# Row numbers of all experts from one product of lane one-hots, ahead of the expert loop

### Which function is being tuned?

```python
B, T, C = x.shape                       # layer input, S = 2048 tokens of 256
E, K = 8, 2
C = math.ceil(1.25 * S * K / E)         # 640 places in each expert
xr = x.reshape(S, d)
probs = jax.nn.softmax(xr @ Wg, axis=-1)
gate_vals, expert_idx = jax.lax.top_k(probs, K)
flat_e = expert_idx.reshape(-1)
oh = jax.nn.one_hot(flat_e, E, dtype=jnp.int32)
pos = jnp.sum((jnp.cumsum(oh, axis=0) - 1) * oh, axis=1)
kept = pos < C                          # place of a choice in its expert
...                                     # dispatch_mask: which choice stands at (expert, place)
dispatched = xr[dispatch_mask.reshape(-1) % S].reshape(E, C, d)
h = jax.nn.relu(jnp.einsum('ecd,edf->ecf', dispatched, w1))       # w1 (8, 256, 1024)
expert_out = jnp.einsum('ecf,efd->ecd', h, w2)                    # w2 (8, 1024, 256)
...                                     # back to the tokens
out = jnp.einsum('ks,ksm->sm', combine_weights, rerouted)
# the whole
x = x + 0.5 * ffn(layernorm(x))
x = x + attention(layernorm(x))
x = x + 0.5 * ffn(layernorm(x))
```

### What was edited?

The lane of a place is its remainder by 128 and the block is its expert and row tile, 40 blocks in all. One one-hot over 128 lanes is made for each of the 32 choices (2 choices of 16 tiles), and beside it an array of facts over the 40 blocks that is zero except in the block of that choice. Then 32 products with 120 columns give the row numbers of all experts at once, ahead of the first gather; another 32 products give the weights, in the first expert's up products. The expert loop has no one-hots, no row products and no copies of row numbers any more. The gather of expert e+2 is issued ahead of the third add of expert e, GpSimd's loop is written out, and ScalarE waits at the end of each loop step for the finished adds of the expert before.

A line of "..." marks what is left out, also inside long stretches of removed lines.

```diff
+BLOCKS = EXPERTS * ROWTILES
+CHOICES = TOPK * TILES
+TO_128 = 1.5 * 2.0 ** 30
+OUTSIDE = 8192.0
...
+        lanes = sb("lanes", [P, CHOICES, P], BF16)
+        facts = sb("facts", [P, CHOICES, FACTS, BLOCKS], BF16)
+        learnt = sb("learnt", [P, FACTS, BLOCKS], F32)
+        nidx = sb("nidx", [P, 3, BLOCKS], F32)
+        row_in = sb("row_in", [P, BLOCKS], U32)
+        row_out = sb("row_out", [P, BLOCKS], U32)
+        rscale = sb("rscale", [P, BLOCKS], F32)
...
-        LEARN_AFTER = {1: (0, 1), 2: (2, 3), 3: (4,)}
-        LEARNT = 4
+        LP = 4
+        LC = CHOICES // LP
+        WEIGHTS_AFTER = 2
+        TAKEN = 2
...
             def gather(e):
-                pool.wait_ge(rows_ok, e + 1)
                 wait(pool, turned, NT * e)
                 pool.sem_inc(s_passed, 1)
                 for r in range(ROWTILES):
                     pool.indirect_dma_start(
                         out=xe[:, r, :], out_offset=None, in_=xn_dram[:, :],
-                        in_offset=bass.IndirectOffsetOnAxis(ap=row_in[:, r:r + 1], axis=0)).then_inc(xe_in[r], 16)
-            def add(e):
-                pool.wait_ge(cur_ok, 2 * (e + 1))
-                for r in range(ROWTILES):
-                    pool.wait_ge(y_ok, ROWTILES * e + r + 1)
-                    pool.sem_inc(s_passed, 1)
-                    pool.indirect_dma_start(
-                        out=acc[:, :], out_offset=bass.IndirectOffsetOnAxis(ap=row_out[:, r:r + 1], axis=0),
-                        in_=ysb[:, r, :], in_offset=None, compute_op=ALU.add).then_inc(added, 16)
+                        in_offset=bass.IndirectOffsetOnAxis(ap=row_in[:, e * ROWTILES + r:e * ROWTILES + r + 1],
+                                                            axis=0)).then_inc(xe_in[r], 16)
+            def add(e, r):
+                pool.wait_ge(y_ok, ROWTILES * e + r + 1)
+                pool.sem_inc(s_passed, 1)
+                pool.indirect_dma_start(
+                    out=acc[:, :], out_offset=bass.IndirectOffsetOnAxis(
+                        ap=row_out[:, e * ROWTILES + r:e * ROWTILES + r + 1], axis=0),
+                    in_=ysb[:, r, :], in_offset=None, compute_op=ALU.add).then_inc(added, 16)
             pool.wait_ge(s_xnout, 16 * LNG)
+            pool.wait_ge(rows_ok, 2)
             gather(0)
             gather(1)
             pool.wait_ge(s_acc, 16 * ACCS)
-            with pool.Fori(1, EXPERTS - 1) as e:
-                add(e - 1)
-                gather(e + 1)
-            add(EXPERTS - 2)
-            add(EXPERTS - 1)
+            for e in range(EXPERTS):
+                for r in range(ROWTILES):
+                    if r == TAKEN and e + 2 < EXPERTS:
+                        gather(e + 2)
+                    add(e, r)
...
-            def learn_first():
-                pe.matmul(learn[:, 0:ROWTILES * FACTS], before[:, :], zeros[:, :], start=True, stop=False,
-                          skip_group_check=True)
-                for t in range(TILES):
-                    pe.wait_ge(takes_ok, t + 1)
-                    for r in range(ROWTILES):
-                        mm = pe.matmul(learn[:, r * FACTS:r * FACTS + ROWFACTS], takes[:, t, r * P:(r + 1) * P],
...
+            def learn_facts(first, n):
+                for c in range(LP):
+                    if first == 0:
+                        pe.wait_ge(lanes_ok, c + 1)
+                        if c == 0:
+                            pe.wait_ge(facts_ok, 2)
+                    for j in range(c * LC, (c + 1) * LC):
+                        mm = pe.matmul(learn[:, first * BLOCKS:(first + n) * BLOCKS], lanes[:, j, :],
+                                       facts[:, j, first:first + n, :], start=(j == 0), stop=(j == CHOICES - 1))
                 mm.then_inc(learn_ok, 1)
-            def learn_rows(e, r):
-                if r == 0:
-                    pe.wait_ge(takes_ok, TILES * (e + 1))
-                    wait(pe, learnt_ok, e)
-                for t in range(TILES):
-                    mm = pe.matmul(learn[:, r * FACTS:(r + 1) * FACTS], takes[:, t, r * P:(r + 1) * P],
-                                   facts[:, e, t, :], start=(t == 0), stop=(t == TILES - 1))
-                if r == ROWTILES - 1:
-                    mm.then_inc(learn_ok, 1)
+            def learn_weights():
+                pe.wait_ge(facts_ok, 5)
+                pe.wait_ge(learnt_ok, 1)
+                learn_facts(ROWFACTS, FACTS - ROWFACTS)
...
-                        for r in LEARN_AFTER.get(f, ()):
-                            learn_rows(e + 1, r)
+                    if isinstance(e, int) and e == 0 and f == WEIGHTS_AFTER:
+                        learn_weights()
...
-            learn_first()
+            learn_facts(0, ROWFACTS)
             for i in range(NT):
                 turn_rows(0, i, FIRST_BANKS[i])
-            up_product(0, True)
-            def expert_step(e, more):
+            up_product(0)
+            with pe.Fori(1, EXPERTS) as e:
                 for r in range(ROWTILES):
                     down_tile(e - 1, r)
                     if r < NT:
                         turn_rows(e, r)
-                up_product(e, more)
-            with pe.Fori(1, EXPERTS - 1) as e:
-                expert_step(e, True)
-            expert_step(EXPERTS - 1, False)
+                up_product(e)
...
-            def copy_learnt(e):
-                act.wait_ge(learn_ok, e + 1)
-                wait(act, rows_ok, e)
-                a = ROWFACTS if isinstance(e, int) and e == 0 else 0
-                act.copy(learnt[:, :, a:], learn[:, 0:ROWTILES * FACTS].rearrange(
-                    "p (r f) -> p r f", f=FACTS)[:, :, a:]).then_inc(learnt_ok, 1)
+            def copy_learnt(i, first, n):
+                act.wait_ge(learn_ok, i + 1)
+                act.copy(learnt[:, first:first + n, :], learn[:, first * BLOCKS:(first + n) * BLOCKS].rearrange(
+                    "p (f b) -> p f b", f=n)).then_inc(learnt_ok, 1)
...
             def copy_down(e, r):
                 act.wait_ge(down_ok, ROWTILES * e + r + 1)
-                if r == 0:
-                    act.wait_ge(cur_ok, 2 * (e + 1))
-                act.activation(ysb[:, r, :], down[r % 2][:, 0:D], ACT.Copy,
-                               scale=rscale[:, r:r + 1]).then_inc(y_ok, 1)
-            def up_part(e, more):
+                at = rscale[:, e * ROWTILES + r:e * ROWTILES + r + 1] if isinstance(e, int) else \
+                    rscale[:, bass.ds(e * ROWTILES + r, 1)]
+                act.activation(ysb[:, r, :], down[r % 2][:, 0:D], ACT.Copy, scale=at).then_inc(y_ok, 1)
...
+            act.wait_ge(s_block, 1)
+            act.activation(facts[:, :, 1, :], facts[:, :, 0, :], ACT.Copy, scale=lane[:, :]).then_inc(facts_ok, 1)
+            copy_learnt(0, 0, ROWFACTS)
...
+            up_part(0)
+            act.wait_ge(rows_ok, 3)
+            with act.Fori(1, EXPERTS) as e:
                 for r in range(ROWTILES):
                     if r < KD:
                         split_w1(e, r)
                     copy_down(e - 1, r)
                     if r < NT:
                         split_rows(e, r)
-                up_part(e, more)
-            with act.Fori(1, EXPERTS - 1) as e:
-                expert_step(e, True)
-            expert_step(EXPERTS - 1, False)
+                up_part(e)
+                act.wait_ge(added, 16 * ROWTILES * e)
...
             dve.wait_ge(s_pos, 1)
-            step(dve.scalar_tensor_tensor(place[:, :], down[1][:, 0:ET], 1.0, cflat, ALU.add, ALU.mult))
-            step(dve.tensor_scalar(place[:, :], place[:, :], -1.0, None, ALU.add))
-            def make_takes(e, ts):
-                for t in ts:
-                    if t == 0:
-                        wait(dve, learn_ok, e)
-                    at = place[:, t + e * TILES:t + e * TILES + 1] if isinstance(e, int) else \
...
+            posv = down[1][:, 0:ET].rearrange("p (e t) -> p t e", e=EXPERTS)
+            for k in range(TOPK):
+                step(dve.tensor_tensor(chosen[:, k, :, :], posv, onehot[:, k, :, :], ALU.mult), k == TOPK - 1)
+            step(dve.tensor_reduce(pos[:, :], chosen[:, :, :, :].rearrange("p k t e -> p (k t) e"), AX.X, ALU.add))
+            step(dve.tensor_scalar(rounded[:, :], pos[:, :], -(P - 1) / 2, TO_128, ALU.add, ALU.add), False)
+            step(dve.tensor_scalar(outside[:, :], pos[:, :], float(CAP), OUTSIDE, ALU.is_ge, ALU.mult))
+            step(dve.tensor_scalar(rounded[:, :], rounded[:, :], -TO_128, None, ALU.add), False)
+            step(dve.scalar_tensor_tensor(base[:, :], expert[:, :, :].rearrange("p k t -> p (k t)"), float(CAP),
+                                          outside[:, :], ALU.mult, ALU.add))
+            step(dve.tensor_tensor(at_block[:, :], base[:, :], rounded[:, :], ALU.add), False)
+            step(dve.tensor_tensor(at_lane[:, :], pos[:, :], rounded[:, :], ALU.subtract))
+            spread = lambda x, n: x.rearrange("p (c o) -> p c o", o=1).to_broadcast([P, CHOICES, n])
```

(176 more changed lines are left out.)

10 lines of the change are left out of this document (1 added, 9 removed).

### Where does the old version spend its time?

One profiled execution on the slowest core, in us unless ns is written; L12 is line 12 of the kernel. 1 busy time (PEld: TensorE's weight loads), 2 busy tenths in 40 slices (PEclk: granted clock), 3 DMA queues, 4 the chain that ended last, 5 costly groups with the idle time before them and its releaser, 6 DMA issues. The chain is left out here.

```text
span 1069.0 us, 22853 instructions
## 1 busy us (share of the span) xinstructions
PE 923.4 (86%) x7726; PEld 724.2 (68%) x7726; DVE 641.3 (60%) x1736; ACT 493.5 (46%) x1123; POOL 236.3 (22%) x198
## 2 busy tenths in 40 slices
PE   6599999999983848979999999877879999999994
PEld 6489999999982632333444344326769999999994
DVE  6765566655424768757777777307765755567540
ACT  6144344543433430545656666663524454444540
POOL 0133343433420450000000000000014333443322
PEclk9999999999995875889999999998569999999997
DMA  9232454324417168950000000001804433544324
GB/s 330 98 92 49 116 128 117 86 62 118 89 21 208 38 148 110 124 115 2 0 1 1 0 0 1 1 1 26 299 26 124 118 79 68 123 123 118 78 26 104
DMA packets 60607, 90.04 MB, mean 84 GB/s; under 512 B 7793, under 2 KB 53105, under 8 KB 59953
## 3 DMA queue, kind: packets, MB, share of 16 engines
q1 hardware_dynamic: 45200, 68.43, 23.2%
q0 software_dynamic: 15360, 20.98, 11.6%
HBM read 67.90 MB, written 26.21 MB: 88 GB/s over the span
## 5 line engine op out<-in xcount | busy, mean ns | idle before, releaser
L1406 ACT ACTIVATE a_probs<-a_score 128x512 f32<-128x512 f32 (+3 forms) x384 | 174.1, 490 | 134.6 <-PE a_score L1312 102.1
L1421 DVE TENSOR_REDUCE a_piecemax<-a_mscore 128x1 f32<-128x512 f32 (+3 forms) x384 | 193.4, 551 | 64.1 <-PE a_mscore L1297 33.4
L1293 PE MATMUL a_mscore<-kt,qt 104*128 (+3 forms) x384 | 129.8, 357 | 19.6 <-SPq L1238 15.2
L1309 PE MATMUL a_score<-qt,kt 104*128 (+3 forms) x384 | 127.8, 339 | 16.8 <-ACT a_probs L1406 7.1
L702 DVE SCALAR_TENSOR_TENSOR hlo_a<-up_a,hhi_a 128x320 fp32r<-128x320 f32 x128 | 62.1, 490 | 85.5 <-ACT hhi_a L526 84.7
L702 DVE SCALAR_TENSOR_TENSOR hlo_b<-up_b,hhi_b 128x320 fp32r<-128x320 f32 x128 | 62.1, 490 | 85.3 <-ACT hhi_b L526 84.6
L1309 PEld LDWEIGHTS a_score<-qt,kt 104*128 (+1 forms) x384 | 37.1, 97 | 108.4 <-ACT a_probs L1406 54.6
L442 PE MATMUL down_a<-w2hi_a,hhi_a 128*128 128x256 f32 x320 | 92.2, 288 | 0.0
L442 PE MATMUL down_b<-w2hi_b,hhi_b 128*128 128x256 f32 x320 | 92.2, 288 | 0.0
L442 PE MATMUL down_b<-w2hi_b,hlo_b 128*128 128x256 f32 x320 | 90.5, 283 | 0.0
L442 PE MATMUL down_a<-w2hi_a,hlo_a 128*128 128x256 f32 x320 | 90.5, 283 | 0.0
(11 more groups left out here) (266 smaller groups left out, 2216.0 us busy)
## 6 DMA issues: line engine op xcount, KB each, us to landing
w1raw_a<-in_L_ffn_w SPq DMA_DIRECT2D x8, 1024.0 KB, 6.5
w2raw_a<-in_L_ffn_w SPq DMA_DIRECT2D x8, 1024.0 KB, 5.7
w1raw_b<-in_L_ffn_w SPq DMA_DIRECT2D x8, 1024.0 KB, 6.8
w2raw_b<-in_L_ffn_w SPq DMA_DIRECT2D x8, 1024.0 KB, 5.6
q_parts<-p_parts SPq DMA_DIRECT2D x4, 768.0 KB, 3.9
qt<-q_parts SPq DMA_DIRECT2D x6, 512.0 KB, 19.9
qt<-q_parts SPq DMA_DIRECT2D x6, 384.0 KB, 14.9
X<-in_L_attn_x SPq DMA_DIRECT2D x4, 512.0 KB, 5.7
```

The source lines that it names most:

```text
L1293: mm = pe.matmul(mscore[m % NM][:, 0:w], qt[:, n * GROUP + hh, i * P:(i + 1) * P], kt[:, n, k0:k0 + w], start=True, stop=True)
L1309: mm = pe.matmul(score[s % NS][:, 0:w], kt[:, n, j * P:(j + 1) * P], qt[:, n * GROUP + hh, q0:q0 + w], start=True, stop=True)
L1406: act.activation(probs[t % 2][hh][:, 0:w], score[s % NS][:, 0:w], ACT.Exp).then_inc(expd, 1)
L1421: dve.tensor_reduce(piecemax[:, hh, t:t + 1], mscore[m % NM][:, 0:MAX_PIECES[t][2]], AX.X, ALU.max, negate=True).then_inc(reduced, 1)
```

### How fast was the old version?

| what | value |
|---|---|
| time, median of 3 runs | 1067.91 us (1067.86 to 1068.45) |
| the profiled execution, span | 1069.0 us |
| TensorE matmuls, busy | 923.4 us (86%) |
| TensorE weight loads, busy | 724.2 us (68%) |
| VectorE, busy | 641.3 us (60%) |
| ScalarE, busy | 493.5 us (46%) |
| GpSimd, busy | 236.3 us (22%) |
| TensorE's share of the chain that ended last | 20% |
| DMA's share of that chain | 3% |

### What was expected?

The prediction took TensorE to set the time in the expert loops, busy 33.57 of 35 us between 160 and 195 us. Its terms summed as 1068 - 32 - 16 + 7 + 4 = 1031 us, range 1021 to 1042.

### What happened to the run time?

Faster: a run takes 3.7% less time than it did.

The kernel after takes 1029.61 us (median of 4 runs, 1026.67 to 1030.52) against 1068.18 us for the kernel before on the same chip (4 runs); the ratio is 0.9632, with a 95% interval of 0.9609 to 0.9655. The profiled executions have spans of 1028.7 and 1069.0 us.

A forecast was written before the change was run, and what follows sets the result against it.

The forecast's parts named there:

- 80 row products in each of 14 experts: Expert loops: 80 row products leave TensorE's stream for each of seven later experts, 2.3 us each, 32 us over two stages.
- TensorE's wait for gathered rows: Ahead of the transposes: six waits each of 9.4 and 8.7 us go; 16 of 18 us counted, first expert may keep one.
- row numbers of all experts ahead of the first gather: Start of each stage: first gather moves from after 39.3 to about 43.6 us; 3.3 us lost each, 7 in all.
- weight products inside the first up product: First up product: 32 products of 120 columns add about 1.8 us a stage, 4 us in all.
- Where the wait came from: Expert loop: the gather of expert e+2, issued between the adds of expert e, comes most of an expert ahead of use.
- the 1 us forecast: Start of each stage: about 1 us returns, as no one-hots of expert 1 stand between the first splits.
- The rival for a slower kernel: Expert loop: gathers delay adds, ScalarE's wait stalls TensorE 3.5 us per expert, 49 in all, near 1080 us; slower: chance 0.02.

### Why was the prediction right?

The prediction was 1031 us, with a range of 1021 to 1042, for a kernel that measured 1029.61 us. The kernel got faster because TensorE, which works without a pause in the expert loop, has fewer matmuls to do there (32.8 us) and no longer waits for gathered rows (23.0 us); 15.5 us are lost again, almost all at the start of the two layers. Two of the four terms of the forecast were mis-sized, the wait by 7 us too little and the start of the layers by 4 us too little. These errors have opposite signs in the sum, so that the total fits to 1.4 us partly by luck:

| term | predicted, us | read from the traces, us |
|---|---|---|
| 80 row products in each of 14 experts | -32 | -32.8 |
| TensorE's wait for gathered rows | -16 | -23.0 |
| row numbers of all experts ahead of the first gather | +7 | +11.3 |
| weight products inside the first up product | +4 | +3.1 |
| outside of these | 0 | +1.1 |
| sum | -37 | -40.3 (of the spans) |

**The products (right).** The forecast was that 80 small products leave the stream for 2.3 us in each expert, less than the sum of their durations. With 80 products of the same shape put back in seven up products of each layer, read by nobody, the kernel took 1062.84 us and its step went from 29.55 to 31.89 us: 2.34 us for 80 products. This is the main cause of the gain, 32.8 of the 55.8 us that the two savings are worth.

**The wait for rows (right that it goes, size too small).** Before, the transposes of the second pair of row tiles stood 4.6 to 5.8 us behind the first pair, now 3.3 us; the excess summed over seven experts is 11.8 us in the first layer and 11.2 in the second. The forecast took six waits for each layer from the list of waits (9.4 and 8.7 us) and took off 2 us in case the first expert kept one. The list had filed a seventh under "issue" (1.3 and 1.4 us ahead of the same transposes), nothing remained in the loop, and each wait also cost a little restart, so that a listed 1.36 us was 1.54 us of the step.

**Where the wait came from (left open by the forecast).** It said that the gathers are now issued most of an expert ahead. That is true (the gathers of one expert begin at 86.25 us for transposes at 107.97 us), but the start alone isn't the cause. The gathers of before went out around the load of w2, a 1 MB transfer, and the fourth row tile's 0.36 us behind it. With the gathers held until about 4.4 us ahead of the transposes, and no one-hots or row products in the loop, the kernel took 1058.38 us; with the same hold and the load of w2 moved behind the gathers it took 1028.59 us. So about 30 us hang on the order of one load and the last gathers. A hold that ended 1.8 us earlier in each step, with the fourth gather ahead of the load, cost nothing at all (1027.17 us). In the median the rows landed 2.8 us after the issue with the late gathers ahead of the load, as in the kernel after, 3.8 and 3.7 us (by layer) with the load in front of the last ones, and 4.7 and 5.3 us in the kernel before. The Trainium skill, DMA: Bandwidth & Descriptors, section on queues, rings and completion order, says that each DMA engine takes turns between the queue rows that have work for it, packet by packet. The landing times here agree in direction, and no run here looks at single packets. Why the kernel before is slower still than the one with the later gathers, 4.7 against 3.8 us, stays open.

**The start of each layer (direction right, size too small).** The forecast was that the row numbers of all experts, now made ahead of the first gather, delay the first up product by 3.3 us in each layer; it became 5.5 and 5.8. In the first layer the row numbers came 4.9 us later and not 4.3. The four lane and two block operations took what was forecast (1.2 and 1.5 us each), but behind them the last eight products, a copy and wider follow-up operations took 1.0 us more than their counterparts, and the forecast had no term for these. The issue of the five gathers then stretched from 5.4 to 6.6 us, which was not forecast. Only 0.6 of the 1 us forecast came back behind the gathers. With VectorE's three wide products moved away from the gathers, the stretch was gone (5.2 us) and the first up product came 1.3 us sooner, so the stretch is VectorE's doing: GpSimd's issue of a gather grew from 0.98 to 2.05 us beside a product of 1280 elements with two inputs in SBUF. Only the second gather grew so much; the third and fourth, beside the same products, took 1.07 and 1.10 us. The Trainium skill, GPSIMD Engine Reference, section Specifications, says that GpSimd shares its SBUF interfaces with VectorE and has contention with instructions of two SBUF inputs; the trace agrees.

**The weight products (size nearly right).** The forecast was that the 32 products for the weights, inside the first up product, cost 1.8 us in each layer; in the first they hold the up products back for 1.7 us (65.00 to 66.67 us). The 3.1 us of the table are a difference of distances, the first up product to the next expert's transposes after and before, less the 2.34 us of the row products that stood in between before.

**The rival for a slower kernel.** It was that five gathers ahead of three adds would hold the adds back until ScalarE's new wait stalls TensorE, 3.5 us in each expert. From 160 to 195 us, more than one step of the loop, TensorE is busy 35.00 of 35.00 us, and all steps take the same 29.55 us, so this costs nothing here.

**What stays open.** The 1.1 us outside of the four terms lie partly ahead of the product that gives the places in the first layer (it starts 0.75 us later after the change) and partly between the two layers (0.5 us); the times of one kernel spread by 3 to 4 us, and nothing was tried on it. Whether the one-hots in VectorE's loop cost anything was not tried by a run of its own; the four terms leave no room for it beyond that 1.1 us.

### What carries over to other kernels?

Where one engine's stream has no gaps, small bookkeeping products inside a loop cost nearly their full time in it, and here it paid to learn the indices of all iterations once, ahead of the loop, even though the first gather starts later for it. When an engine waits for a gather, look at what else is in flight in front of it: with late gathers, moving a 1 MB load behind them was worth 30 us here, as much as starting them much earlier. Add to a list of waits the gaps that it files under "issue" at the same instruction, or measure the distance between two fixed instructions instead.

### What did the hardware show that was not expected?

- Late gathers alone cost nothing, and neither did the load. Held to 6.2 us ahead of the transposes, with the fourth gather ahead of the load of w2, they cost nothing; held to about 4.4 us, with the load in front of the fourth, they cost 29 us; held to about 4.4 us with the load behind all of them, nothing again. No run lies between the first two, so where the cost sets in is not shown.
- GpSimd's issue of an indirect gather (0.95 to 1.14 us) took 2.05 us beside VectorE's products of two SBUF inputs, and the length follows from when the issue begins. An issue that began while a wide product (1024 or 1280 elements, two inputs in SBUF) still had more than 0.1 us to run ended 0.81 to 0.86 us after the end of that product. The products that ended at 48.51, 49.91 and 51.32 us have the issues that ended at 49.36, 50.74 and 52.14 us. With the products moved away, the three gathers that then fell beside them took 1.10, 1.09 and 1.10 us. In the loop with the gathers held to about 4.4 us, VectorE's split of w1 has two SBUF inputs as well and was running when the fourth gather's issue began: it took 1.63 to 1.78 us there. The fifth gather of the same loop began beside a split whose one input lies in PSUM (109.89 to 110.58 us) and took 0.95 us. That an issue waits out the product is read from these times; only the move of the three products was tried by a run.
